# A decoder block on one core: cross attention's tables built ahead of the first tiles, bias parts split behind the loop, last groups in another order

**Profiler page.** The page is one execution under the profiler, slowest core; times in us unless marked ns, Lnnn a source line. Parts: engine busy times, 40 slices in busy tenths (PEclk is TensorE's granted clock), DMA queues, the critical chain, the costliest instruction groups (busy, mean ns, idle before and its releaser), DMA issues. The chain is left out here.

```text
span 388.7 us, 10585 instructions
## 1 busy us (share of the span) xinstructions
PE 364.0 (94%) x3489; PEld 262.7 (68%) x3489; DVE 300.7 (77%) x934; ACT 164.8 (42%) x395; POOL 278.8 (72%) x417
## 2 busy tenths in 40 slices
PE   8999999999999999999999999999899999997971
PEld 3475677777677777767767766777676666756751
DVE  2656888988889889798889888888565567799771
ACT  3172444454355345435535532534356445423320
POOL 5135978777677776677776687878978888586475
PEclk9999999999999999999999999999999999999997
DMA  7993592300210120031412003003000233134720
GB/s 232 336 277 81 150 316 85 83 15 15 49 37 26 25 63 17 16 70 35 158 37 47 16 19 80 15 16 81 17 29 14 80 99 108 56 123 158 232 98 16
DMA packets 38077, 33.32 MB, mean 86 GB/s; under 512 B 4426, under 2 KB 37225, under 8 KB 38025
## 3 DMA queue, kind: packets, MB, share of 16 engines
q1 hardware_dynamic: 35432, 28.68, 25.7%
q0 software_dynamic: 1456, 3.37, 3.0%
q10 hardware_dynamic: 1136, 0.60, 0.7%
HBM read 15.58 MB, written 13.78 MB: 76 GB/s over the span
## 5 line engine op out<-in xcount | busy, mean ns | idle before, releaser
L1545 POOL TENSOR_TENSOR s_t<-s_t,causal 128x512 f32<-128x512 f32 x63 | 79.9, 1288 | 16.2 <-ACT s_t L881 16.2
L500 PE MATMUL bank<-h1t,w_qkv 128*128 128x512 f32 x112 | 53.2, 597 | 2.6 <-DVE x L1128 2.6
L1115 DVE TENSOR_TENSOR s_t<-sbank,causal 128x512 f32<-128x512 f32 x65 | 43.6, 674 | 1.3 <-PE sbank L521 1.0
L1537 POOL TENSOR_TENSOR state_wide<-state,own_pair 128x256 f32<-128x256 f32 x28 | 17.2, 614 | 31.0 <-DVE state L1106 29.3
L881 ACT ACTIVATE s_t<-sbank 128x512 f32<-128x512 f32 x63 | 33.8, 588 | 7.8 <-PE sbank L521 7.7
L521 PE MATMUL sbank<-arena 32*128 32x256 f32 x512 | 36.7, 400 | 0.0
L560 PE MATMUL bank<-s_t,vp 128*32 128x128 f32 x1024 | 34.6, 275 | 2.0 <-POOL s_t L1545 1.1
L638 PE MATMUL bank<-w_out,attn_t 128*128 128x256 f32 x128 | 34.4, 391 | 0.9 <-DVE attn_t L1195 0.7
L507 PE MATMUL bank<-w_qkv,h1t 128*128 128x256 f32 x128 | 34.1, 389 | 0.0
L1553 POOL TENSOR_TENSOR rr<-ve,neg_half 128x3 f32<-128x3 f32 x36 | 32.0, 888 | 3.0
L731 PE MATMUL sbank<-h1t,w 128*128 128x512 f32 x72 | 33.2, 597 | 0.5 <-ACT h1t L881 0.5
(11 more groups left out here) (215 smaller groups left out, 831.5 us busy)
## 6 DMA issues: line engine op xcount, KB each, us to landing
rden_t<-rden SPq DMA_DIRECT2D x64, 64.0 KB
rows<-x SPq DMA_DIRECT2D x32, 128.0 KB, 1.7
x<-in_x SPq DMA_DIRECT2D x7, 512.0 KB, 7.5
out<-x SPq DMA_DIRECT2D x7, 512.0 KB
we<-in_we SPq DMA_DIRECT2D x1, 2048.0 KB
rows<-empty SPq DMA_DIRECT2D x1, 1419.0 KB, 6.8
rows<-empty SPq DMA_DIRECT2D x1, 1408.0 KB, 7.1
xmask<-in_mask POOLq DMA_DIRECT2D x2, 616.0 KB, 6.5
```

Of the source, the lines that this page charges most:

```text
L500: mm = pe.matmul(dst[:, :], w_qkv[:, ch, cb * P:(cb + 1) * P], h1t[:, g % 3, ch, :], start=(ch == 0), stop=(ch == CH - 1))
L1115: dve.tensor_tensor(s_t[:, r, :, :], sbank[r][:, :].rearrange("p (s q) -> p s q", s=4), causal[:, :].unsqueeze(1).to_broadcast([P, 4, P]), ...
L1545: pool.tensor_tensor(s_t[:, r, :, :], s_t[:, r, :, :], causal[:, :].unsqueeze(1).to_broadcast([P, 4, P]), ALU.mult)\
```

**Old kernel.**

| | before |
|---|---|
| median time | 391.17 us |
| profiled execution | 390.68 us, span 388.7 us |
| granted TensorE clock, mean | 0.995 |
| busy: TensorE (PE) | 364.0 us, 94% |
| busy: VectorE (DVE) | 300.7 us, 77% |
| busy: GpSimd (POOL) | 278.8 us, 72% |
| busy: ScalarE (ACT) | 164.8 us, 42% |

**Task.**

```python
x = x + attn(layernorm(x))                 # q, k = relu(.) + eps; kv and k summed over the tokens so far
    # out = num / max(q . k_cum, eps), 16 heads of 16
x = x + xattn(layernorm(x), ctx, mask)     # q k^T / 16, softmax, v, Wo: 77 keys, one head of 256
x = x + ffn(layernorm(x))
    # shared: ln(silu(x1) * x2) @ w3 for all tokens
    # 512 tokens (index_b, index_t): top-1 of 8 experts, softmax of two scores weighs both outputs
```

**Modification.** Loads: `w_xk` is loaded first of all, `w_xv` and `w_xq` behind the first four tiles and ahead of the QKV weights; context and `b_xqkv` move to ScalarE's queue. TensorE makes the context products ahead of the first transposes, with 14 warm-up products instead of 20, and the score tables between the transposes; the bias row and value tables stay behind the first q, k and v. In the loop VectorE does `by_queries` of the second half behind the numerators' scaling, and `split_biases` moves from steps 16, 20, 24, 28 to units 3 to 6 behind the loop. In the tail, `to_features` of the first routed unit goes behind the output products of the unit before, the transposes of the routed units go between the two halves of the gate products, one normalization goes ahead of evictions, the exponential of the weights goes one unit later, and GpSimd waits for `pair_ready` ahead of one sum.

```diff
@@ -399,18 +399,19 @@
             def chunks(name):
                 return A[name].rearrange("(c p) n -> p c n", p=P)
 
+            load(w_xk, chunks("w_xk"), w_xk_in)
             for h in range(2):
                 load(x[:, 2 * h:2 * h + 2, :], x_v[0][:, 2 * h:2 * h + 2, :], x_first[h])
+            load(w_xv, chunks("w_xv"), w_xvq_in)
+            load(w_xq, chunks("w_xq"), w_xvq_in)
             for n in (1, 0, 2):
                 part = slice(n * D, (n + 1) * D)
-                load(w_qkv[:, :, part], chunks("w_qkv")[:, :, part], w_part_in[n] if n < 2 else b_qkv_in)
+                load(w_qkv[:, :, part], chunks("w_qkv")[:, :, part], w_qk_in if n < 2 else b_qkv_in)
             load(b_qk[:, :], A["b_qk"], b_qkv_in)
             load(b_v[:, :], wide("b_v"), b_qkv_in)
             load(x[:, GT:2 * GT, :], x_v[1], x_in[1])
-            for dst, name in ((ctx_t, "ctx_t"), (w_xk, "w_xk"), (w_xv, "w_xv"), (w_xq, "w_xq"), (w_xo, "w_xo")):
-                load(dst, chunks(name), w_x_in)
-            load(b_xqkv[:, :, :], A["b_xqkv"], w_x_in)
-            load(b_xo[:, :], wide("b_xo", KX), w_x_in)
+            load(w_xo, chunks("w_xo"), w_xo_in)
+            load(b_xo[:, :], wide("b_xo", KX), w_xo_in)
             load(x[:, 2 * GT:3 * GT, :], x_v[2], x_in[2])
             load(w_12[:, :, :], chunks("w_12"), w_ffn_in)
             for c in range(2):
...
@@ -650,41 +651,41 @@
                     z_features(pe, i - NT - 2)
                     y_products(pe, i - NT - 2)
 
-            def prep(pe):
-                pe.wait_ge(w_x_in, 16 * 7)
+
+            def context(pe, n, fo):
+                mm = None
+                w = (w_xk, w_xv)[n]
+                for ec in range(CH):
+                    mm = pe.matmul(sbank[2 * n + fo][:, 0:NB * KX], w[:, ec, fo * P:(fo + 1) * P],
+                                   ctx_t[:, ec, :], start=(ec == 0), stop=(ec == CH - 1))
+                mm.then_inc(prep_pe, 1)
+
+            def score_table(pe, eo):
+                pe.wait_ge(prep_act, 2)
+                for fc in range(CH):
+                    mm = pe.matmul(sbank[eo][:, 0:NB * KX], w_xq[:, fc, eo * P:(eo + 1) * P],
+                                   xk_t[:, fc, :], start=(fc == 0), stop=(fc == CH - 1))
+                mm.then_inc(prep_pe, 1)
+
+            def score_bias(pe):
                 pe.wait_ge(qk_ready, 4)
-                for n, (w, out) in enumerate(((w_xk, 0), (w_xv, 2))):
-                    for fo in range(CH):
-                        for ec in range(CH):
-                            mm = pe.matmul(sbank[out + fo][:, 0:NB * KX], w[:, ec, fo * P:(fo + 1) * P],
-                                           ctx_t[:, ec, :], start=(ec == 0), stop=(ec == CH - 1))
-                        mm.then_inc(prep_pe, 1)
-                    if n == 0:
-                        for t in range(AHEAD - 2, AHEAD):
-                            wait(pe, h1t_ready, t - 1)
-                            tr_h1(t, bank[2 + t % 2])
-                for eo in range(CH):
-                    pe.wait_ge(prep_act, 2)
-                    for fc in range(CH):
-                        mm = pe.matmul(sbank[eo][:, 0:NB * KX], w_xq[:, fc, eo * P:(eo + 1) * P],
-                                       xk_t[:, fc, :], start=(fc == 0), stop=(fc == CH - 1))
-                    mm.then_inc(prep_pe, 1)
-                pe.wait_ge(prep_act, 4)
                 pe.wait_ge(prep_dve, 1)
                 for fc in range(CH):
                     mm = pe.matmul(sbank[2][:, 0:NB * KX], bq_wide[:, fc, :], xk_t[:, fc, :],
                                    start=(fc == 0), stop=(fc == CH - 1))
                 mm.then_inc(prep_pe, 1)
-                for pr in range(2):
-                    if pr:
-                        pe.wait_ge(prep_act, 5)
-                    for i in range(2):
-                        bt = 2 * pr + i
-                        for fc in range(CH):
-                            mm = pe.matmul(sbank[3 - 3 * pr][0:KX, i * D:(i + 1) * D], xv_t[:, fc, bt * KX:(bt + 1) * KX],
-                                           w_xo[:, fc, :], start=(fc == 0), stop=(fc == CH - 1))
-                    mm.then_inc(prep_pe, 1)
+
+            def value_tables(pe, pr):
+                pe.wait_ge(w_xo_in, 16 * 2)
                 pe.wait_ge(prep_act, 6)
+                for i in range(2):
+                    bt = 2 * pr + i
+                    for fc in range(CH):
+                        mm = pe.matmul(sbank[3 - 3 * pr][0:KX, i * D:(i + 1) * D], xv_t[:, fc, bt * KX:(bt + 1) * KX],
+                                       w_xo[:, fc, :], start=(fc == 0), stop=(fc == CH - 1))
+                mm.then_inc(prep_pe, 1)
+
+            def centre_w3(pe):
                 pe.wait_ge(prep_dve, 3)
                 pe.matmul(sbank[1][:, 0:D], lnb_wide[:, :], w_3[:, :], start=True, stop=False, skip_group_check=True)
                 pe.matmul(sbank[1][:, D:2 * D], mean128[:, :], w_3c[:, :], start=False, stop=True,
...
@@ -830,24 +831,38 @@
 
 
             pe.wait_ge(ones_set, 1)
-            for n in range(20):
+            for n in range(14):
                 pe.matmul(sbank[3][:, :], ones16[:, :], ones16[:, 0:1].to_broadcast([P, 512]), start=True, stop=True)
+            pe.wait_ge(w_xk_in, 16 * 3)
+            for fo in range(CH):
+                context(pe, 0, fo)
+            pe.wait_ge(w_xvq_in, 16 * 2)
+            for fo in range(CH):
+                context(pe, 1, fo)
             pe.wait_ge(ident_in, 16)
             for t in range(GT):
                 wait(pe, h1t_ready, t - 1)
                 tr_h1(t, bank[2 + t % 2])
+
+                if t % 2:
+                    score_table(pe, t // 2)
+            pe.wait_ge(w_qk_in, 16 * 2)
             for blk in range(4):
-                pe.wait_ge(w_part_in[BLOCKS[blk] // CH], 16)
+                wait(pe, prep_act, (5, 6, 6, 6)[blk])
                 qk_block(0, blk, sbank[blk])
             pe.wait_ge(b_qkv_in, 16 * 3)
             values(0)
             for t in range(GT, AHEAD - 2):
                 wait(pe, h1t_ready, t - 1)
                 tr_h1(t, bank[2 + t % 2])
-            prep(pe)
+            score_bias(pe)
+            for t in range(AHEAD - 2, AHEAD):
+                wait(pe, h1t_ready, t - 1)
+                tr_h1(t, bank[2 + t % 2])
+                value_tables(pe, t % 2)
+            centre_w3(pe)
             pe.wait_ge(init_dve, 5)
-            pe.wait_ge(w_attn_in, 16 * 2)
-            pe.wait_ge(consts_in, 16 * 4)
+            pe.wait_ge(consts_in, 16 * 6)
             pe.wait_ge(h1t_ready, AHEAD)
             for i in range(NT + 4):
                 step(pe, i)
...
@@ -865,12 +880,16 @@
                     if q == FIRST_M - 1 and half:
                         pe.wait_ge(block_ready, 1)
                     gate_products(pe, q, half, expert, load_expert if FIRST_M - 1 <= q < NU else None)
-                    if half == (0 if q == FIRST_M else 1):
+                    if half == (0 if FIRST_M <= q < NU else 1):
                         z_features(pe, q - 1)
-                to_features(pe, q + 1)
+
+                if q != FIRST_M - 1:
+                    to_features(pe, q + 1)
                 if q == GATHERED:
                     route_ranks(pe)
                 y_products(pe, q - 1, expert, load_expert if q == FIRST_M - 1 else None)
+                if q == FIRST_M - 1:
+                    to_features(pe, q + 1)
                 if q == GATHERED - 1:
                     route_logits(pe)
 
...
@@ -947,20 +966,15 @@
                     evict_features(i - NT)
                     norm_h3(i - NT + 1)
 
-            def prep(act):
-                act.wait_ge(w_x_in, 16 * 7)
-                for n, (dst, i) in enumerate(((xk_t, 1), (xv_t, 2))):
-                    for fo in range(CH):
-                        act.wait_ge(prep_pe, 2 * n + fo + 1)
-                        act.activation(dst[:, fo, :], sbank[2 * n + fo][:, 0:NB * KX], ACT.Identity,
-                                       bias=b_xqkv[:, i, fo:fo + 1]).then_inc(prep_act, 1)
-
-                    parities(0, n)
-                for eo in range(CH):
-                    act.wait_ge(prep_pe, 5 + eo)
-                    copy(w_score[:, eo, :], sbank[eo][:, 0:NB * KX]).then_inc(prep_act, 1)
-                act.wait_ge(prep_pe, 7)
-                copy(c_score[:, :], sbank[2][:, 0:NB * KX]).then_inc(prep_act, 1)
+            def evict_context(n, fo):
+                dst, i = ((xk_t, 1), (xv_t, 2))[n]
+                act.wait_ge(prep_pe, 2 * n + fo + 1)
+                act.activation(dst[:, fo, :], sbank[2 * n + fo][:, 0:NB * KX], ACT.Identity,
+                               bias=b_xqkv[:, i, fo:fo + 1]).then_inc(prep_act, 1)
+
+            def evict_table(eo):
+                act.wait_ge(prep_pe, 5 + eo)
+                copy(w_score[:, eo, :], sbank[eo][:, 0:NB * KX]).then_inc(prep_act, 1)
 
 
             def norm_h3(n):
...
@@ -1021,29 +1035,46 @@
```

(62 more changed lines are left out.)

**Estimate beforehand.** TensorE was taken to bound the kernel at the start and in the loop. Gains of 1.8 (start), 2.3 (loop) and 0.1 us (tail) sum to 4.2 us, taking 391.17 to 387.0 us, range 384.6 to 389.6.

**Effect.** The edit saved 1.5% of the run time.

| | before | after |
|---|---|---|
| median time | 391.46 us (390.69 to 392.54, 4 runs) | 385.32 us (384.98 to 385.75, 4 runs) |
| ratio to before | | 0.9847 (95% interval 0.9821 to 0.9873) |
| profiled execution | 390.68 us, span 388.7 us | 384.98 us, span 383.0 us |
| granted TensorE clock, mean | 0.995 | 0.992 |
| busy PE / DVE / POOL / ACT | 364.0 / 300.7 / 278.8 / 164.8 us | 360.4 / 298.2 / 281.2 / 164.2 us |

The change saves 6.1 us (5.9 us from the 391.17 us at which the forecast started), against 4.2 us in the forecast. The two spans differ by 5.7 us. Where they come from is read by the same instruction in both traces: subtract its start after from its start before, and watch where that lead grows. The score products mark the loop's steps, the dense gate products the units behind it.

The account below looks back on a forecast made before the run.

Parts of the forecast that it names:

- The by-queries split: In the loop, splitting the two by-queries products should bring a few tenths of a us at most.
- The splits: In the loop, TensorE's four waits for the residual sum, 2.6 us in all, around VectorE's bias splits should go.
- slack in the first dense groups: Behind the loop, VectorE was said to have slack in the first dense groups; no size given.
- The start: Before the loop, context products go ahead: loop starts at 28.5 us, 0.9 us given back to new waits, worth 1.8 us.
- The tail: In the tail, evictions start earlier and output products fill the gathered-rows wait: 0.4 us gained, 0.3 us lost.
- The other side: QKV weights late, early part loses 2 us, routing chain 2.3 us, tail 1 us: 392.2 us; chance of slower 0.05.

**Why the prediction was right in its direction and range, and too small.**

The forecast was 387.0 us (384.6 to 389.6), from gains of 1.8 us at the start, 2.3 us in the loop and 0.1 us in the tail; the time is 385.32 us. The main cause of the gain is VectorE's stream in the loop. TensorE is the bound there, and it waited for two results that VectorE made late because other work stood ahead of them: the scaled numerators in seven groups (2.3 us) and the residual sum in the steps with bias splits (3.0 us). Together the loop gave 5.3 of the 5.7 us between the spans. With the second by-queries product alone put back in place, the kernel took 387.06 us; with the splits alone put back, 389.28 us.

- **The by-queries split, forecast "a few tenths at most".** This is the step that missed: it measured 2.3 us. In the trace before, TensorE's matmul rows show only 0.7 us in 3 waits for the numerators. The weight loads of the output projection showed them: 3.2 us in 11 waits in the loop before, 1.4 us in 4 after.
- **The splits, forecast 2.3 us with the by-queries part.** That waits for the residual sum would go was right in mechanism. The forecast put all four waits, 2.6 us, to the four steps with splits; three of them were (2.3 us), one of 0.3 us stands in step 1 and stayed, and the last step with a split had none. The start of the score products shows the gain as 3.0 us in the loop, seen at steps 17, 21 and 25, and the weight loads agree (waits for the sum of 3.8 us before, 0.9 after). But "slack in the first dense groups" failed: units 3 to 6, where the splits now are, lost 1.2 us (the lead over the kernel before fell from 6.73 to 5.49 us). Net of that, the move is worth 1.8 us beside the rest. In the kernel before it alone left the time at 391.42 us, where falls of the clock, seen in its profile, covered what the trace shows as a gain in the loop (2.9 us). How the forecast came to 2.3 us from 2.6 us and "a few tenths" it does not say.
- **The start, forecast 1.8 us.** It was said that the loop could start at 28.5 us and that 0.9 us would go to waits for the QKV weights and the later tiles. The loop started at 28.62 us, and no wait for those weights came. The loss was another: VectorE stood at the mask conversion in step 0 until the mask's load landed, and TensorE lost 1.2 us to the denominators behind it. The change had itself put off that load's issue, from 24.86 to 27.99 us. What was left is 1.4 us. With the load issued ahead of the ninth tile's mean and variance on GpSimd the kernel took 383.33 us, and the lead stayed whole between steps 0 and 1. So the term was near in size, and its reason was wrong.
- **The parts are not additive.** Moved alone, the by-queries part had gained 2.4 us by step 28 and gave 1.4 back there, as a 72x8 sum that took 0.16 us before took 1.22 us. In the changed kernel with the splits put back, the same happened in step 28, and in step 24 a cast of 0.42 us took 1.37 us; this is why that kernel lost more than the 3.0 us. With the numerators earlier, these small bias operations start behind GpSimd's products instead of ahead of them. Both moves together avoid that, as the splits no longer meet those products. The Trainium skill, page "SBUF — State Buffer", section "Who interferes with whom", says that VectorE and GpSimd share a port pair as an exclusive lock, and that a VectorE operation with two SBUF inputs contends with a GpSimd operation that reads SBUF. The trace of the kernel before agrees: a 128x8 subtraction that started 0.05 us behind a GpSimd sum took 2.31 us, 347.92 to 350.23, and the sum ran from 347.87 to 350.21; where it started ahead of the sum it took 0.17 us.
- **The tail, forecast 0.1 us.** It gave 0.2 us, but that the two are near is luck. The output products did fill the wait for the gathered rows, and ScalarE's copies came out from under them as said (1.27 us). That GpSimd's new wait is what keeps the subtraction short was not shown: with the wait out it also took 0.17 us, as the sum then started behind it. In the profiles the stretch from the last dense unit to the end took 43.4 us before, 42.6 us with the old order in the changed kernel and 43.2 us with the new one. So 0.8 us came without the new order, most likely from the short subtraction, and the new order cost 0.6 us, each read from a single profile.
- **The clock, not forecast.** The medians differ by 6.1 us, the spans of the two profiles by 5.7. In one profile with the old start and tail the granted clock fell to 0.50 twice for a few us, and the fall at the start cost 1.63 us. In 25 of 32 executions the kernel before had a mean clock of 0.991 or lower, and the kernels with the new start and tail in 1 of 22, so such falls are likely common before and rare after; the mean clock does not show where they lie. This fits the remaining 0.4 us, which is argued and not shown; how much of it comes from the start and how much from the tail was not separated.
- **The other side.** The parts of the case for 392.2 us add up to 387.0 + 2 + 2.3 + 1 = 392.3 us, which changes nothing. None of them came in full: the QKV weights made no wait, units 3 to 6 took 1.2 of the loop's 5.3 us, and the new order of the tail cost 0.6 us.

The tail's own worth stays open: with it put back alone the median was 385.89 us, its interval covers the change's time, and its best profile was 0.8 us shorter.

**What to carry to other kernels.**

Where one engine is the bound, look at the stream of the engine that feeds it for work that nobody waits for yet, standing ahead of a result that is waited for; moving one of two products behind it brought the result 0.6 us earlier and was worth 0.3 us in each of seven groups. Read these waits at the weight loads too, since the matmul rows hide them. When a stage is made to start earlier, list every load that its first step needs: the next one to land takes part of the gain, here 1.2 of 2.6 us. Look up also what its issue waits for, as the change can put that off: here by 3.1 us. And before a reordering is given credit, compare with the old order in the changed kernel: the tail gained 0.2 us, close to the forecast, but 0.8 us without its new order.

**What was not expected of the hardware.**

- Small VectorE operations stretched several times over beside GpSimd's elementwise work: a 72x8 sum took 1.22 us instead of 0.16, an 8x512 cast to bf16 1.37 us instead of 0.42. In these traces it turned on who started first: the cast was short where it began 0.02 us ahead of GpSimd's product and long where it began 0.19 us behind one.
- The granted clock fell to 0.50 behind an idle time of TensorE that is nearly the same in executions where it stayed at 1.00 (2.54 us of idle with a fall, 2.50 and 2.21 us without).
- The landing of the same two loads of 256 KB each, `w_xv` and `w_xq`, behind the same loads varied between executions: the products that wait for them began at 8.61, 9.06 and 10.06 us.
